# Two float32r parts for the aggregation of layers 1 and 2 in a gated graph network

## The edit

The masks of all groups are stored as float32r (the same 0 and 1). For layers 1 and 2 ScalarE copies the bank `ps_t` twice: first to `nat_hi` in float32r, then to `nat` in float32. GpSimd subtracts `nat_hi` from `nat` into `nat_lo` in float32r. The aggregation of these layers multiplies both parts by the mask, two float32r matmuls for each graph that accumulate in one bank, and waits for GpSimd's subtraction. The bank `ps_t` is released by the second copy. `nat` shrinks from three buffers to two, one for each layer. Layer 0's aggregation stays in float32.

```diff
-        mask_all = sb("mask_all", [P, B * N])
+        mask_all = sb("mask_all", [P, B * N], f32r)
...
-        nat = [sb(f"nat{k}", [P, COLS]) for k in range(RING)]
+        nat = [sb(f"nat{p}", [P, COLS]) for p in range(2)]
+        nat_hi = [sb(f"nat_hi{k}", [P, COLS], f32r) for k in range(RING)]
+        nat_lo = [sb(f"nat_lo{k}", [P, COLS], f32r) for k in range(RING)]
...
+            def natural_lo(st):
+
+                pool.wait_ge(nat_taken[st.l], st.g + 1)
+                pool.tensor_tensor(nat_lo[st.ring][:, :], nat[st.l - 1][:, :], nat_hi[st.ring][:, :].bitcast(f32),
+                                   ALU.subtract).then_inc(nat_done[st.l], 1)
...
+                def naturals_lo(when):
+                    for st in prepared(s, it, "transpose", when):
+                        if st.l:
+                            natural_lo(st)
+
+                naturals_lo("own")
                 third = s == at[(0, TURNED)] - 1
                 if third:
                     transferred_lo(Step(s + 1, it))
...
                 for st in first_steps(s, it, TAKE):
                     if not third:
                         transferred_lo(st)
+                naturals_lo("early")
                 for st in first_steps(s, it, STATISTICS):
                     inverse_deviation(st)
...
                 for st in gates(s - 1, it):
                     if st.l < L - 1:
                         state_lo(st)
+                naturals_lo("late")
...
-                    act.copy(nat[st.ring][:, :], ps_t[:, :]).then_inc(nat_done[st.l], 1)
+                    act.copy(nat_hi[st.ring][:, :], ps_t[:, :]).then_inc(nat_hi_done[st.l], 1)
+                    if st.g0 >= 1 or st.in_loop:
+                        act.wait_ge(nat_done[st.l], st.g)
+                    act.copy(nat[st.l - 1][:, :], ps_t[:, :]).then_inc(nat_taken[st.l], 1)
...
-                    pe.wait_ge(nat_done[last.l], last.g + 1)
+                    pe.wait_ge(nat_taken[last.l], last.g + 1)
...
                 if st.l == 0:
-                    rows = relu_nat[st.parity]
+                    parts, edges = [relu_nat[st.parity]], mask_all[:, :].bitcast(f32)
                     pe.wait_ge(relu_done, st.g + 1)
                     wait_for_mask(pe, st.g)
                 else:
-                    rows = nat[st.ring]
+                    parts, edges = [nat_hi[st.ring], nat_lo[st.ring]], mask_all[:, :]
                     pe.wait_ge(nat_done[st.l], st.g + 1)
...
-                    ins = pe.matmul(ps_g[:, cols], rows[:, cols], mask_all[:, bass.ds(st.g * COLS + b * N, N)],
-                                    start=True, stop=True)
+                    for rows in parts:
+                        ins = pe.matmul(ps_g[:, cols], rows[:, cols], edges[:, bass.ds(st.g * COLS + b * N, N)],
+                                        start=rows is parts[0], stop=rows is parts[-1])
```

More of the change, by code:

```diff
@@ L169, in gnn_residual_kernel @@
         transposed = layer_sems("transposed")
-        nat_done = layer_sems("nat_done")
+        nat_taken, nat_hi_done, nat_done = layer_sems("nat_taken"), layer_sems("nat_hi_done"), layer_sems("nat_done")
         h_hi_done, h_lo_done = layer_sems("h_hi_done"), layer_sems("h_lo_done")
@@ L878, in transpose_out @@
                 else:
-                    pe.wait_ge(nat_done[L - 1], F + 1)
+                    pe.wait_ge(nat_taken[L - 1], F + 1)
                 transpose4(ps_t, h[L][st.parity]).then_inc(out_transposed, 1)
```

## The program it belongs to

```python
h = relu(layernorm(x))                            # (64, 128, 128)
A = (adj != 0)
for i in range(3):
    m = einsum('bnd,de->bne', h, weight[i])
    aggr = einsum('bst,bsd->btd', A, m)
    gi, gh = aggr @ w_ih.T + b_ih, h @ w_hh.T + b_hh
    r = sigmoid(gi_r + gh_r); z = sigmoid(gi_z + gh_z)
    n = tanh(gi_n + r * gh_n)
    h = (1 - z) * n + z * h
out = x + h
```

## The kernel as it stood

| | before |
|---|---|
| time, median of 3 | 287.69 us |
| the profiled execution | 286.88 us, span 285.1 us |
| TensorE (PE) busy | 272.2 us, 95% |
| VectorE (DVE) busy | 211.3 us, 74% |
| ScalarE (ACT) busy | 192.6 us, 68% |
| GpSimd (POOL) busy | 154.5 us, 54% |
| granted TensorE clock, mean | 0.992 |
| chain that ended last | PE 81%, DVE 7%, DMA 3%, ACT 3%, POOL 1% |

### Its profile

The page is one execution under the profiler, slowest core; times in us unless marked ns, Lnnn a source line. Parts: engine busy times, 40 slices in busy tenths (PEclk is TensorE's granted clock), DMA queues, the critical chain, the costliest instruction groups (busy, mean ns, idle before and its releaser), DMA issues.

```text
span 285.1 us, 5138 instructions
## 1 busy us (share of the span) xinstructions
PE 272.2 (95%) x1437; PEld 227.0 (80%) x1437; DVE 211.3 (74%) x463; ACT 192.6 (68%) x345; POOL 154.5 (54%) x130
## 2 busy tenths in 40 slices
PE   7895998999999999999999999999999999999991
PEld 7683686888888888888888888888888888888880
DVE  3968876695977877886987877788667775665575
ACT  3673885867668686867678686866877747656632
POOL 2533547365274858466464857465745756543530
PEclk9999999999999999999999999999999999999996
DMA  8392051405025163534527163533416064220023
GB/s 214 90 219 79 1 127 57 113 0 140 10 68 121 42 107 110 94 90 96 124 64 156 40 108 113 88 97 84 66 51 98 37 110 80 32 37 2 2 39 109
DMA packets 104740, 23.65 MB, mean 83 GB/s; under 512 B 83984, under 2 KB 103056, under 8 KB 104720
## 3 DMA queue, kind: packets, MB, share of 16 engines
q1 hardware_dynamic: 103920, 23.02, 37.3%
q10 hardware_dynamic: 800, 0.39, 0.5%
HBM read 15.80 MB, written 7.60 MB: 82 GB/s over the span
## 4 chain that ended last, share of the span: by engine, by line
PE 81%; DVE 7%; DMA 3%; issue 3%; ACT 3%; POOL 1%; SPq 1%; DVEq 0%; ACTq 0%; POOLq 0%
PE ps_g L903 14%; PE ps_r L910 7%; PE ps_r L912 7%; PE ps_r L911 7%; PE ps_z L912 7%; PE ps_z L910 7%; PE ps_z L911 7%; PE ps_t L855 5%; PE ps_hn L910 4%; PE ps_in L910 3%; PE ps_hn L912 3%; PE ps_in L911 3%; PE ps_in L912 3%; PE ps_hn L911 3%; DMA x_all<-in_x_dram 1%
## 5 line engine op out<-in xcount | busy, mean ns | idle before, releaser
L393 POOL TENSOR_TENSOR zd<-z,zd 128x512 f32<-128x512 f32 x47 | 60.1, 1279 | 48.4 <-DVE zd L719 48.1
L706 DVE SCALAR_TENSOR_TENSOR rh<-ps_hn,bh,r 128x512 f32<-128x512 f32 x48 | 36.0, 751 | 47.9 <-ACT r L529 43.4
L399 POOL TENSOR_TENSOR h_lo<-h,h_hi 128x512 fp32r<-128x512 f32 x30 | 38.9, 1297 | 44.5 <-ACT h_hi L569 44.5
L554 ACT ACTIVATE ps_n<-rh,bi 128x512 f32<-128x512 f32 x47 | 32.5, 692 | 16.0 <-DVE rh L712 16.0
L569 ACT CAST h_hi<-h 128x512 fp32r<-128x512 f32 x30 | 18.6, 622 | 34.2 <-DVE h L725 34.1
L529 ACT ACTIVATE r<-ps_r,b_rz 128x512 f32<-128x512 f32 x48 | 32.9, 686 | 10.1 <-PE ps_r L912 9.9
L719 DVE TENSOR_TENSOR zd<-h,ps_n 128x512 f32<-128x512 f32 x46 | 31.5, 684 | 10.2 <-ACT ps_n L554 7.7
L903 PEld LDWEIGHTS ps_g<-mask_all,nat 128*128 128x128 f32 x256 | 33.0, 191 | 5.3 <-ACT nat L505 3.1
L903 PE MATMUL ps_g<-mask_all,nat 128*128 128x128 f32 (+1 forms) x256 | 34.2, 276 | 1.0 <-ACT nat L505 1.0
L697 DVE TENSOR_TENSOR g_lo<-ps_g,g_hi 128x512 fp32r<-128x512 f32 x48 | 33.0, 689 | 1.9 <-ACT g_hi L523 1.7
L523 ACT CAST g_hi<-ps_g 128x512 fp32r<-128x512 f32 x48 | 28.1, 585 | 8.2 <-PE ps_g L903 8.2
(11 more groups left out here) (117 smaller groups left out, 631.4 us busy)
## 6 DMA issues: line engine op xcount, KB each, us to landing
x_all<-in_x_dram SPq DMA_DIRECT2D x16, 256.0 KB, 3.0
adj_raw<-in_adj_dram SPq DMA_DIRECT2D x16, 256.0 KB, 3.3
x_squares<-in_x_dram SPq DMA_DIRECT2D x52, 64.0 KB, 2.3
bounce<-relu_squares SPq DMA_DIRECT2D x13, 256.0 KB, 2.0
h<-bounce SPq DMA_DIRECT2D x52, 64.0 KB, 2.6
out_dram<-x_squares SPq DMA_DIRECT2D x52, 64.0 KB, 2.0
out_dram<-out_rows SPq DMA_DIRECT2D x2, 256.0 KB, 2.5
out_dram<-relu_nat SPq DMA_DIRECT2D x1, 256.0 KB, 2.6
```

The lines of the kernel that those rows point to most:

```text
L393: pool.tensor_tensor(zd[st.ring][:, :], z_sb[st.ring][:, :], zd[st.ring][:, :], ALU.mult) \
L399: pool.tensor_tensor(h_lo[st.l + 1][st.parity][:, :], state(st.l + 1, st)[:, :], h_hi[st.l + 1][st.parity][:, :].bitcast(f32), ALU.subtract) \
L554: act.activation(ps_n[st.n % 2][:, :], rh[st.ring][:, :], ACT.Tanh, bias=bi[:, 2:3]).then_inc(n_done[st.l], 1)
L706: dve.scalar_tensor_tensor(out=rh[st.ring][:, :], in0=ps_hn[:, :], scalar=bh[:, 2:3], in1=r_sb[st.ring][:, :], op0=ALU.add, op1=ALU.mult). ...
```

## Expected

The prediction took TensorE, busy in nearly every slice, to bound the kernel. It summed 287.7 + 10 (steady rounds) + 14 (six same-slot steps) + 0 (TensorE's work), rounded down for overlap to 309 us, range 296 to 326 us.

## Measured

New time over old: 1.132, so slower.

The changed kernel takes 326.65 us (median of 4 runs, 323.99 to 329.49), beside 287.62 us before. The ratio of the means is 1.132, with a 95% interval of 1.125 to 1.138. The profiled execution is the longest of the four, 329.49 us, and the ratio leaves it out as a slow run; in the other three the mean granted clock is the same within a hundredth (0.955 to 0.965, here 0.956).

What follows compares the result with a forecast made beforehand.

Steps and rivals of the forecast that it cites:

- TensorE's own work would not change: On TensorE in layers 1 and 2: eight float32r matmuls cost at most about 0.96 us against 0.89 us; counted as zero.
- the feared 0.22 us for each: Slower case: a 128-column float32r matmul costs as much as a whole float32 one, adding 28 us, 337 us; chance 1 in 10.
- the hoped 0.06 us: Faster case: each 128-column float32r matmul takes this, saving 14 us over 32 aggregations; with half the waits absorbed, 286 us.
- In the steady rounds GpSimd's order would cost 0.9 us in each of 11 rounds, 10 us: Layer 1's aggregation waits because GpSimd makes the natural low part only behind the state's: 0.9 us in 11 rounds, 10 us.
- Layer 2, for which nothing was counted: Layer 2's aggregations have a slot of slack before they need the low part, so no wait was counted.
- Six steps that turn and aggregate in one slot would wait 2.3 us each, 14 us: At the start and end, second copy, GpSimd's update and its subtraction delay the aggregation 2.3 us, six times, 14 us.
- the slot from which the prediction worked: Same-slot step where the copy ended at 36.02; GpSimd's update until 37.06 would put the subtraction's end near 38.36.
- The sum of 309 us: Whole kernel: 287.7 + 10 + 14 + 0, rounded down for a little overlap; 0.93 chance of slower.
- an overlap that no row showed: In the whole-kernel sum: a little overlap was assumed, and the total rounded down to 309 us.
- The added work on ScalarE and GpSimd would cost nothing by itself: On ScalarE and GpSimd before 32 aggregations: only the waits decide, and the sum has no term for the added work itself.

## Afterwards

### Why the prediction was right in direction and too small

The main cause of the measured outcome: TensorE, which had no slack, waits for a low part that GpSimd makes late, and the granted clock halves behind six of the seven longest of these waits. With the same eight float32r matmuls, the same copies on ScalarE and the same subtraction on GpSimd, but no wait for it, the kernel took 289.06 us instead of 326.65, beside 287.62 before.

The prediction said 309 us, 21 us slower, with 326 as its upper end. Measured were 326.65 us, at that end: 39 us slower, 1.8 times as much. Point by point:

- **TensorE's own work would not change: right.** Eight float32r matmuls of 128 columns took 0.94 us behind a wait and 0.84 us without one, eight float32 passes 0.89 us. They start 0.11 us apart, half of what a float32r product of 512 columns takes (0.23 us), though they have a quarter of its columns. Neither the feared 0.22 us for each nor the hoped 0.06 us occurred. The Trainium skill, in "TensorE: Matmul & The Clock Gate", section "LDWEIGHTS (loading the stationary operand)", gives the columns divided by 1.2 GHz as a load's time, an estimate of 107 ns for 128. The spacing here agrees with it, but the recorded loads read 0.19 us each and overlap, and that the load is what sets the spacing was not isolated.
- **In the steady rounds GpSimd's order would cost 0.9 us in each of 11 rounds, 10 us: about right.** The trace after has 13 such waits of layer 1, with 11.0 us. From start to start a round took 0.88 or 1.07 us more where the wait's row reads 0.62 or 0.81. With the natural low part ahead of the state's low part, and nothing else changed, 20.0 us came off, waits and clock together. Layer 2, for which nothing was counted, waits three times, 2.1 us.
- **Six steps that turn and aggregate in one slot would wait 2.3 us each, 14 us: right in sum, with some luck.** They wait 4.08, 1.11, 2.62, 2.00, 2.01 and 2.19 us, 14.0 in all. In the last four the subtraction stands behind GpSimd's update, as foretold. In the first the update itself has to wait for VectorE (1.63 us) and holds the subtraction back. In the second, the slot from which the prediction worked, the update had ended before the second copy, and the subtraction waited only for that. The long first and the short second wait cancel by luck. With these six alone back on float32 and the second copy, 17.3 us came off, again waits and clock together.
- **The sum of 309 us is where it failed: a wait was priced at its own length.** No term stood for the clock, and nearly 3 us were taken off for an overlap that no row showed. TensorE's idle time grew by 26.8 us, against 24 forecast before that rounding; but its busy time grew by 15.8 us with the same number of matmuls. The granted clock fell from a mean of 0.992 to 0.956, in six stretches behind waits of 1.6 to 4.1 us. With useless matmuls in place of the idle time the clock was 0.993, and the kernel was 7.9 us faster by the medians, and 10.9 by the profiled executions, where the changed kernel's is its longest. Not all of the 15.8 us is clock: a round at full clock grew by 0.26 us more than its wait's row, which for 22 waits is an estimate of some 5 us.
- **The added work on ScalarE and GpSimd would cost nothing by itself: right.** The kernel that multiplies the high part twice, and so doesn't wait for the low one, still carries 41.8 us of subtractions on GpSimd and the second copies. It took 289.06 us, 1.2 us more than the kernel before took beside it (287.90). A subtraction there took 1.28 us, and a like operation on VectorE 0.68 us. "GPSIMD Engine Reference" of the Trainium skill, section "3.1 Elementwise — side-by-side cycle accounting", has a measured ratio of 1.96 between the two engines for an addition of 2048 float32 elements; 1.28 to 0.68 is 1.88, near it.

The wait's two places explain nearly all: the order on GpSimd alone 20.0 us, the six steps alone 17.3, together 37.3 of 39.0. What the 1.2 us of the kernel without the wait are stays open.

### What to carry to other kernels

Before a part of an operand moves to a slower engine, look in the timeline at where that engine's order puts the new instruction, and when the consumer wants it: here the same subtraction one place earlier, with the same work, was worth 20.0 us. Where the consumer is a TensorE without slack, price a wait in the matmuls behind it too; the trace's granted clock tells how much, and here about 8 of the 39 us were clock (11 in the profiled execution). A step with producer and consumer in the same slot can't hide an added engine in the chain, and is to be priced on its own.

### What was not expected of the hardware

- Useless matmuls made a kernel faster: 87 float32 matmuls of 128 columns in time that was idle raised the mean clock from 0.956 to 0.993 and took 7.9 us off.
- The length of a wait doesn't settle whether the clock falls. In the changed kernel a wait of 1.57 us was followed by half clock (0.58 over 4 us), and the second longest, 2.62 us, was not (1.00 over 4 us). With the six steps that turn and aggregate in one slot put back on float32, one of 2.04 us was not either (1.00 over 8 us). In the kernel that multiplies the high part twice and doesn't wait, the clock fell near 27 us (the first row below), behind waits of 1.55 and 1.44 us for the state; the kernel before has the same two waits there (1.54 and 1.45 us), and its clock stayed (the second).

```profile
27.00:31.00 4.00, 3.84 (x15) 3.26 (x15) 3.56 (x14) 3.86 (x8) 1.54 (x2) 0.59 0.02 4
```

```profile
27.00:31.00 4.00, 3.42 (x20) 2.76 (x21) 3.65 (x14) 3.28 (x7) 1.46 (x2) 1.00 0.01 4
```
